# Filter layer of a graph network: nine unread bf16 products per batch, four buffers, softplus from the modulus, root by logarithm

## The chip, the cores and the metric

The program runs on one core of a Trainium2 chip. The metric is the device time of one execution in microseconds (us); lower is better. The clock of TensorE (PE) is granted by the chip at one of two levels, 1.2 and 2.4 GHz; the profile shows it as a share, 0.50 or 1.00, and below they are called the low and the high level.

## The reference, cut to what matters

50,000 nodes and 50,000 edges sorted by target pass through four layers, each followed by a residual sum and a normalisation over 64 features: two Chebyshev convolutions, a continuous-filter convolution (the layer that changes), an attention layer and a transformer layer.

```python
x = _layernorm(x + _L1_gnn_ref(x, edge_attr_48, edge_attr_64, ...))
# in _L1_gnn_ref, BETA = 0.5, THRESHOLD = 14:
h = softplus_b(rbf @ W1 + b1) @ W2 + b2
ef = (edge_f @ W3 + b3) @ W4 + b4
m = new_node[src] * h + ef
out = jax.ops.segment_sum(m, dst, num_segments=n_nodes)
```

## The kernel before, in words

`build` (from L2678 on) calls a setup and five layer functions one after the other; `window_filter` is the third, from about 1780 to 2705 us of the span. The nodes are cut into 500 tiles of S = 100; each tile has a window of K = 128 edges. U = 5 tiles make a batch, WB = 100 batches make the layer. What happens to a batch b:

- SP loads five 112-row pieces of the transposed edge features (`stackT`, L1397) and the tile's own node rows (`left`, L1402). POOL gathers source rows with five indirect transfers (`rows`, L1418).
- PE multiplies the 48 radial features by W1 (`radial`, `pZ`, L1440). VectorE (DVE) takes min(z, 14) into `low` (L1526), ScalarE (ACT) takes Exp (L1477) and Ln (L1479) of it, DVE takes max(low, z) into `soft` (L1534).
- PE multiplies `soft` by W2 (`filters`, `pH`, L1457; `soft` is the stationary side) and `stackT` by the folded weights (`features`, `pE`, L1448). DVE forms rows * pH + pE (`messages`, L1517 and L1519) and the one-hot matrix (`hot`, L1540).
- PE adds the messages of each target (`sums`, `pG`, L1467). DVE adds `left` (`z`, L1550) and takes mean and variance (`stats` L1554, `mv` L1558). After every second batch it takes the inverse root of ten variances per row in twelve small steps (L1563 to L1574), and ACT writes ten normalised tiles (L1487) and stores them (L1490).

The engines work in order, each through its own list. The list is made by `stagger`: some steps are written out at both ends and a hardware loop of two batches stands between. In a step, PE does radial of the next batch, filters of this one, sums of the one before, features of the next. Every tile exists twice, chosen by the parity of the batch; `pZ` exists once, and `pG` twice. All products are float32. PE's queue for a batch is `radial`, `filters`, `sums`, `features`; in the trace a float32 product appears as two records.

`pool_dma_sem` gives every layer semaphores of its own for the gathers; they are waited for at L1517 and in the two later layers.

Of the kernel before, what the change touches and what calls it, by code (L numbers as in the profile page):

```python
# [123 lines left out]
class Program:  # L124
    def __init__(self, nc, a, out, keep):
        self.nc, self.a, self.out = nc, a, out
        self.count = 0
        self.raised, self.taken, self.keep = {}, {}, keep

# [9 lines left out]
    def pool_dma_sem(self, name):  # L139

        self.count += 1
        return self.keep.enter_context(self.nc.semaphore(f"{name}_{self.count}"))

# [1185 lines left out]

def window_filter(k, x, out):  # L1330
# [3 lines left out]
    B0 = 3  # L1334
    UK = U * K
    FEATURES = D + R
    with k.stage() as ctx:
        rows = sb(ctx, "rows", [K, 2, U, D])
        s_rows = [k.pool_dma_sem("s_rows") for _ in range(2)]
        stackT = sb(ctx, "stackT", [2 * D, 2, UK])  # L1340
# [4 lines left out]
        left = sb(ctx, "left", [S, 2, U, D])  # L1345
        z = sb(ctx, "z", [S, 2, U, D])
        y = sb(ctx, "y", [S, 2, U, D])
        stats = sb(ctx, "stats", [S, U, 6])
        mv = sb(ctx, "mv", [S, 2 * U, 2])
        var = sb(ctx, "var", [S, 2 * U])  # L1350
        rstd = sb(ctx, "rstd", [S, 2 * U])
        shift = sb(ctx, "shift", [S, 2 * U])
        e = sb(ctx, "e", [S, 2 * U])
        p = sb(ctx, "p", [S, 2 * U])
# [13 lines left out]
        pG = [ps(ctx, "pG", [S, 512]) for _ in range(2)]  # L1368
        names = ("s_w", "s_w34", "s_fold", "s_we", "s_one", "s_two", "s_v", "s_Z", "s_E", "s_H", "s_G", "s_soft", "s_used", "s_msg", "s_hot",
                 "s_Gused", "s_rstd", "s_y", "s_mv", "s_out", "s_tick", "s_low", "s_exp", "s_ln")  # L1370
        (s_w, s_w34, s_fold, s_we, s_one, s_two, s_v, s_Z, s_E, s_H, s_G, s_soft, s_used, s_msg, s_hot,
         s_Gused, s_rstd, s_y, s_mv, s_out, s_tick, s_low, s_exp, s_ln) = (sem(ctx, n) for n in names)
        s_in, s_left = ([sem(ctx, n) for _ in range(2)] for n in ("s_in", "s_left"))
        banks = ((0, slice(0, B0 * K), slice(0, B0 * K)), (1, slice(0, (U - B0) * K), slice(B0 * K, UK)))
        view = lambda t: t[:, 0:U * D].rearrange("e (u d) -> e u d", d=D)
        pair = lambda r: out.rearrange("(j i) d -> i j d", i=S)[:, bass.ds(r * (2 * U), 2 * U), :]
        with nc.Block() as block:

            @block.sync
            def _(sp):  # L1380
# [12 lines left out]
                def load(b, starts):  # L1393
                    if b >= 2:
                        sp.wait_ge(s_E, b - 1)
                    for u, start in enumerate(starts):
                        sp.dma_start(stackT[0:FEATURES, b % 2, u * K:(u + 1) * K], a["edge_T"][:, bass.ds(start, K)]).then_inc(s_in[b % 2], 16)  # L1397

                def load_left(b):
                    if b >= 2:  # L1400
                        sp.wait_ge(s_Gused, b - 1)
                    sp.dma_start(left[:, b % 2, :, :], nodes(x, b)).then_inc(s_left[b % 2], 16)  # L1402
                load(0, begins(0))
                load(1, begins(1))
                for b in range(WB):
                    load_left(b)
                    if b + 2 < WB:
                        load(b + 2, begins(b + 2))
# [3 lines left out]
            def _(pool):  # L1412
                for b in range(WB):
                    if b >= 2:
                        pool.wait_ge(s_used, b - 1)
                    for u in range(U):
                        t = b * U + u
                        pool.indirect_dma_start(rows[:, b % 2, u, :], None, x,  # L1418
                                                bass.IndirectOffsetOnAxis(ap=k.w_src[:, t:t + 1].bitcast(U32), axis=0)).then_inc(s_rows[b % 2], 16)

            @block.tensor
            def _(pe):
# [5 lines left out]
                pe.matmul(pG[0][0:1, 0:D], b3[:, :], w4[:, :], start=True, stop=False)  # L1428
                pe.matmul(pG[0][0:1, 0:D], k.ones[0:1, 0:1], b4[:, :], start=False, stop=True).then_inc(s_w34, 1)
# [4 lines left out]
                def radial(b, h, r):  # L1434
                    pe.wait_ge(s_in[h], r * (16 * U) + 16 * U)
                    if begun(b):
# [1315 lines left out]
```

## Time and profile before

| | us |
|---|---|
| median of three runs | 5508.38 (5493.11 to 5509.08) |
| the profiled execution | 5480.64 |
| its span | 5475.3 |
| filter layer, first `radial` to the end of the last `sums` | 1795.30 to 2694.85 |
| PE busy in the span | 4535.4 (83%) |
| DVE busy | 3798.0 (69%) |
| POOL busy | 3134.6 (57%) |
| ACT busy | 1374.5 (25%) |

The busy shares are averages over layers with different limits, so each layer is read by itself. The page also has a row with the granted clock of PE in 40 slices of some 137 us each; the filter layer covers the slices 14 to 20.

### The profile page before, as it was taken

What the parts mean: (1) busy time and instruction counts of PE and PEld (TensorE: products, weight loads), DVE (VectorE), ACT (ScalarE), POOL (GpSimd) and SP (SyncE); (2) the same over time, 40 slices, a digit from 0 to 9 for tenths busy, and PEclk for the clock granted to TensorE, in tenths of its full rate; (3) what the DMA queues carried; (4) which work ended last, traced back from release to release, by engine and by line L of the source; (5) the groups of instructions that cost most, each with busy time, mean ns of one, the idle gap of its engine ahead of it and who ended that gap; (6) DMA issues with size and microseconds to landing.
All of it is one profiled execution on the core that took longest, in us unless ns stands there. A gap on an engine that the chain in (4) does not pass through costs nothing. (4 is left out here: it accounts for less than half of the span.)

```text
span 5475.3 us, 74520 instructions
## 1 busy us (share of the span) xinstructions
PE 4535.4 (83%) x19353; PEld 3726.0 (68%) x19353; DVE 3798.0 (69%) x10880; ACT 1374.5 (25%) x3257; POOL 3134.6 (57%) x2805
## 2 busy tenths in 40 slices
PE   7929999889998899999667777488888888888882
PEld 4518999888887677777567777366666666666662
DVE  8854445477777566666667778357777777777786
ACT  0001111111111233333223333232322223222221
POOL 0017777676665555555477777246655565656643
PEclk9965555555555555555555555565555555555555
DMA  4033444333333333333334443211111111111110
GB/s 99 0 111 77 86 88 85 78 80 80 78 78 72 73 77 81 78 78 80 78 86 93 98 97 89 49 37 38 39 32 37 38 35 39 33 33 40 36 24 12
DMA packets 776336, 348.18 MB, mean 64 GB/s; under 512 B 664079, under 2 KB 723179, under 8 KB 773639
## 3 DMA queue, kind: packets, MB, share of 16 engines
q1 hardware_dynamic: 441027, 197.74, 15.0%
q0 software_dynamic: 82112, 84.18, 8.4%
q10 hardware_dynamic: 253000, 64.01, 5.4%
q8 instruction: 77, 1.26, 0.1%
q14 instruction: 120, 0.98, 0.1%
HBM read 255.81 MB, written 89.86 MB: 63 GB/s over the span
## 5 line engine op out<-in xcount | busy, mean ns | idle before, releaser
L1098 POOL DMA_INDIRECT rows<-scaled,w_src x1000 | 954.8, 955 | 408.0 <-issue 301.2
L1418 POOL DMA_INDIRECT rows<-x,w_src x500 | 475.6, 951 | 447.8 <-DVEq L1518 303.0
L1659 POOL DMA_INDIRECT rows<-x,w_src x500 | 561.6, 1123 | 180.8 <-issue 151.2
L2076 PE MATMUL pY<-wyv,rowsT 67*128 67x387 f32 x1000 | 643.5, 793 | 0.0
L2015 POOL DMA_INDIRECT rows<-x,w_src x500 | 558.0, 1116 | 142.6 <-issue 141.0
L2022 POOL TENSOR_TENSOR cen<-cen,gamma 100x1280 f32<-100x1280 f32 x75 | 252.7, 3370 | 640.5 <-DVE cen L2329 640.4
L2099 PE MATMUL pO<-vw,hot 128*100 128x192 f32 x1000 | 417.9, 519 | 73.2 <-DVE vw L2291 66.5
L1244 PE MATMUL pA<-hot,rows 128*64 128x100 f32 x2000 | 380.5, 376 | 77.8 <-DVE hot L1293 63.6
L2263 DVE TENSOR_TENSOR prod<-pY,xd 128x390 f32<-128x390 f32 x250 | 140.2, 561 | 411.5 <-ACT value L2161 411.4
L2076 PEld LDWEIGHTS pY<-wyv,rowsT 67*128 67x128 f32 x1000 | 306.0, 312 | 146.0 <-issue 128.7
L2100 PE MATMUL pO<-ws,xT 65*100 65x192 f32 x1000 | 396.6, 497 | 0.0
L1244 PEld LDWEIGHTS pA<-hot,rows 128*64 128x64 f32 x2000 | 322.8, 224 | 106.5 <-issue 97.3
L1257 PE MATMUL pC<-wa,aT 64*100 64x64 f32 x2000 | 381.2, 374 | 0.0
L1276 ACT ACTIVATE aT<-pA 64x500 f32<-64x500 f32 x200 | 116.1, 580 | 1011.8 <-PE pA L1244 1011.8
L1253 PE MATMUL pB<-wx,xT 65*100 65x64 f32 x2000 | 361.2, 367 | 0.0
L1257 PEld LDWEIGHTS pC<-wa,aT 64*100 64x100 f32 x2000 | 343.9, 276 | 23.2
L1253 PEld LDWEIGHTS pB<-wx,xT 65*100 65x100 f32 x2000 | 356.4, 286 | 0.5 <-issue 0.5
L2067 PEld LDWEIGHTS pD<-xg,hotT 100*128 100x128 f32 x1000 | 239.8, 312 | 151.3 <-issue 148.6
L1293 DVE TENSOR_SCALAR hot<-iota_s,w_rel,w_weight 128x100 f32<-128x100 f32 x1000 | 274.5, 355 | 98.0 <-DVE y L1308 50.5
L1672 PE MATMUL pE<-er,hotT 100*128 100x1 f32 x1000 | 217.3, 349 | 115.6 <-DVE hotT L1780 115.6
L2099 PEld LDWEIGHTS pO<-vw,hot 128*100 128x100 f32 x1000 | 238.2, 267 | 105.6 <-DVE vw L2291 81.6
L1672 PEld LDWEIGHTS pE<-er,hotT 100*128 100x128 f32 x1000 | 213.0, 325 | 121.6 <-DVE hotT L1780 95.5
(289 smaller groups left out, 9220.4 us busy)
## 6 DMA issues: line engine op xcount, KB each, us to landing
hotT<-rel_rows SPq DMA_DIRECT2D x100, 500.0 KB
stackT<-in_edge_T_dram SPq DMA_DIRECT2D x500, 56.0 KB
rows<-x,w_src POOLq DMA_INDIRECT x1500, 2.7
rows<-scaled,w_src POOLq DMA_INDIRECT x1000, 2.6
xin<-in_x_dram ACTq DMA_DIRECT2D x100, 125.0 KB
hidden<-y SPq DMA_DIRECT2D x100, 125.0 KB
scaled<-y SPq DMA_DIRECT2D x100, 125.0 KB
xin<-hidden ACTq DMA_DIRECT2D x100, 125.0 KB
```

The costliest lines, as they stand in the source:

```text
L1098: pool.indirect_dma_start(self.rows[:, h, u, 0:D], None, self.table, bass.IndirectOffsetOnAxis(ap=self.k.w_src[:, t:t + 1].bitcast(U32), a ...
L1244: ins = pe.matmul(pA[h][:, u * S:(u + 1) * S], g.rows[:, h, u, :], hot[:, h, u, :], start=True, stop=True)
L1253: pe.matmul(pB[:, u * D:(u + 1) * D], xT[:, h, u * S:(u + 1) * S], wx[:, :], start=True, stop=True)
L1257: ins = pe.matmul(pC[:, u * D:(u + 1) * D], aT[:, h, u * S:(u + 1) * S], wa[:, :], start=True, stop=True)
L1293: ins = dve.tensor_scalar(hot[:, h, u, :], k.iota_s[:, :], k.w_rel[:, t], k.w_weight[:, t], ALU.is_equal, ALU.mult)
L1418: pool.indirect_dma_start(rows[:, b % 2, u, :], None, x, bass.IndirectOffsetOnAxis(ap=k.w_src[:, t:t + 1].bitcast(U32), axis=0)).then_inc( ...
L1659: pool.indirect_dma_start(rows[:, b % RB, u, :], None, x, bass.IndirectOffsetOnAxis(ap=k.w_src[:, t:t + 1].bitcast(U32), axis=0)).then_inc ...
L1672: ins = pe.matmul(pE[b % 2][:, u:u + 1], hotT[:, b % 2, u * K:(u + 1) * K], er[:, b % 2, u:u + 1], start=True, stop=True)
L2015: pool.indirect_dma_start(rows[:, q % RQ, u, 0:D], None, x, bass.IndirectOffsetOnAxis(ap=k.w_src[:, t:t + 1].bitcast(U32), axis=0)).then_i ...
L2076: ins = pe.matmul(pY[p % 2][:, i, 0:Y3 + HD], rowsT[:, t // Q % 2, t % Q, :], wyv[:, :], start=True, stop=True)
L2099: pe.matmul(pO[:, i * HD:(i + 1) * HD], hot[:, p // UP % 2, t % UT, :], vw[:, p % 2, i, :], start=True, stop=False)
L2100: ins = pe.matmul(pO[:, i * HD:(i + 1) * HD], xT[:, t // Q % 2, t % Q, :], ws[:, :], start=False, stop=True)
```

## The change

Only `window_filter` does other work; the two later layers get a base count added to the waits for their gathers, because the gather semaphores are now shared and keep counting.

1. After `filters`, after `sums` and after `features` PE does three bf16 products of 512 columns on a tile of ones, into a bank that nobody reads: nine per batch (`keep_busy`).
2. The loops are written out in full on PE, ACT and DVE, in a new order.
3. `rows`, `stackT` and `left` get four buffers instead of two, `z` three pairs; `pG` falls from two banks to one.
4. Softplus: ACT takes the modulus of z out of `pZ`, then Exp of its negative, then Ln(1 + .); DVE forms max(z, 0) + that in one instruction. The minimum on DVE goes.
5. The inverse root: ACT takes Ln and Exp(-0.5 .), DVE does one Newton step (five small steps per two batches, and the variance). ACT normalises one batch per step, three steps later than before.

```diff
+def keep_busy(pe, bank, ones, n):
+    for _ in range(n):
+        pe.matmul(bank[:, :], ones[:, 512:512 + K], ones[:, 0:512], start=True, stop=True)
...
-    B0 = 3
+    RB, SB, LB = 4, 4, 4
...
+        busy = sb(ctx, "busy", [K, 512 + K], BF16)
...
-        pG = [ps(ctx, "pG", [S, 512]) for _ in range(2)]
+        pG = ps(ctx, "pG", [S, 512])
+        pF = ps(ctx, "pF", [K, 512])
...
-                stagger(pe, WB, (1, radial), (0, filters), (-1, sums), (1, features))
+                pe.wait_ge(s_one, 4)
+                for st in range(-1, WB + 1):
+                    if 0 <= st < WB:
+                        filters(st)
+                        keep_busy(pe, pF, busy, 3)
+                    if st + 1 < WB:
+                        radial(st + 1)
+                    if 0 <= st - 1:
+                        sums(st - 1)
+                        keep_busy(pe, pF, busy, 3)
+                    if st + 1 < WB:
+                        features(st + 1)
+                        keep_busy(pe, pF, busy, 3)
...
-                    act.wait_ge(s_low, b + 1)
-                    act.activation(low[:, :], low[:, :], ACT.Exp).then_inc(s_exp, 1)
+                    act.wait_ge(s_Z, b + 1)
+                    if b:
+                        act.wait_ge(s_soft, b)
+                    act.activation(low[:, :].rearrange("d (i e) -> d i e", i=2), pZ[:, :, 0:HK], ACT.Abs).then_inc(s_abs, 1)
+                    act.wait_ge(s_abs, b + 1)
+                    act.activation(low[:, :], low[:, :], ACT.Exp, scale=-1.0).then_inc(s_exp, 1)
...
+                def root(g):
+                    act.wait_ge(s_var, g + 1)
+                    act.activation(rstd[:, g % 3, :], var[:, g % 3, :], ACT.Ln).then_inc(s_lnv, 1)
+                    act.wait_ge(s_lnv, g + 1)
+                    act.activation(rstd[:, g % 3, :], rstd[:, g % 3, :], ACT.Exp, scale=-0.5).then_inc(s_rstd, 1)
...
+                for st in range(-1, WB + 5):
+                    if st + 1 < WB:
+                        softplus(st + 1)
+                    if st % 2 and 0 <= (st - 3) // 2 < WB // 2:
+                        root((st - 3) // 2)
+                    if 0 <= st - 4 < WB:
+                        normalise(st - 4)
...
-                    for i, c, t in banks:
-                        ins = dve.tensor_tensor(soft[0:D, h, t], low[:, t], pZ[:, i, c], ALU.max)
-                    ins.then_inc(s_soft, 1)
+                    dve.scalar_tensor_tensor(soft[0:D, b % 2, :].rearrange("d (i e) -> d i e", i=2), pZ[:, :, 0:HK], 0.0,
+                                             low[:, :].rearrange("d (i e) -> d i e", i=2), ALU.max, ALU.add).then_inc(s_soft, 1)
...
-                stagger(dve, WB, (0, one_hots), (1, minimum), (0, message), (1, softplus), (-1, combine))
+                for st in range(-1, WB + 5):
+                    if 0 <= st < WB:
+                        message(st)
+                        one_hots(st)
+                    if st % 2 == 0 and 0 <= (st - 4) // 2 < WB // 2:
+                        polish((st - 4) // 2)
+                    if 0 <= st - 1 < WB:
+                        combine(st - 1)
+                    if st + 1 < WB:
+                        softplus(st + 1)
```

The order of two engines shows it best. PE in a step of the middle before: `pH` is `filters`, `pG` `sums`, `pE` `features`, `pZ` `radial` of the batch after.

```order
L1457 MATMUL pH<-w_148,soft 128x64 x5
L1467 MATMUL pG<-messages,hot 100x64 x5
L1448 MATMUL pE<-we,stackT 128x64 x5
L1440 MATMUL pZ<-stackT,w_147 64x384
L1440 MATMUL pZ<-stackT,w_147 64x256
```

PE in the same step of the change; `pF` is the bank that nobody reads.

```order
L1471 MATMUL pH<-w_146,soft 128x64 x5
L1346 MATMUL pF<-busy 128x512 x3
L1456 MATMUL pZ<-stackT,w_145 64x320 x2
L1480 MATMUL pG<-messages,hot 100x64 x5
L1346 MATMUL pF<-busy 128x512 x3
L1463 MATMUL pE<-we,stackT 128x64 x5
L1346 MATMUL pF<-busy 128x512 x3
```

`radial` now stands between `filters` and `sums`, and three groups of products have come in. DVE in a step of the middle before, an odd one without the root:

```order
L1540 TENSOR_TENSOR hot<-iota_s,w_rel 128x500
L1526 TENSOR_SCALAR low<-pZ 64x384
L1526 TENSOR_SCALAR low<-pZ 64x256
L1517 TENSOR_TENSOR messages<-rows,pH 128x320
L1519 TENSOR_TENSOR messages<-messages,pE 128x320
L1534 TENSOR_TENSOR soft<-low,pZ 64x384
L1534 TENSOR_TENSOR soft<-low,pZ 64x256
L1550 TENSOR_TENSOR z<-pG,left 100x320
L1554 BN_STATS stats<-z 100x6 x5
L1558 BN_AGGR mv<-stats 100x2 x5
```

DVE in the change, in a step with a Newton step:

```order
L1561 TENSOR_TENSOR messages<-rows,pH 128x320
L1563 TENSOR_TENSOR messages<-messages,pE 128x320
L1575 TENSOR_TENSOR hot<-iota_s,w_rel 128x500
L1599 TENSOR_TENSOR e<-rstd 100x10
L1600 TENSOR_TENSOR e<-e,var 100x10
L1601 TENSOR_SCALAR e<-e 100x10
L1602 TENSOR_TENSOR rstd<-rstd,e 100x10
L1603 SCALAR_TENSOR_TENSOR shift<-mv,rstd 100x10
L1585 TENSOR_TENSOR z<-pG,left 100x320
L1588 BN_STATS stats<-z 100x6 x5
L1591 BN_AGGR mv<-stats 100x2 x5
L1569 SCALAR_TENSOR_TENSOR soft<-pZ,low 64x640
```

The two minima are gone, `soft` is one instruction and stands last, behind `z`, `stats` and `mv`. On ACT the changed layer has one load of function tables, at its start, as before.

## Rows read from the trace of the kernel before

**Rows 1.** Page, part 2: PEclk is TensorE's granted clock in 40 equal slices, in tenths.

```profile
PEclk9965555555555555555555555565555555555555
```

**Rows 2.** Busy time of stretches: stretch, us, PE, PEld, DVE, ACT, POOL (instructions), PEclk, DMA, GB/s.

```profile
35.00:305.00 270.00, 270.00 (x800) 148.54 (x798) 236.03 (x782) 0.00 (x0) 0.00 (x0) 1.00 0.10 24
1795.00:2695.00 900.00, 846.86 (x3400) 674.66 (x3400) 593.45 (x2367) 309.69 (x690) 466.13 (x490) 0.50 0.37 78
```

**Rows 3.** Timeline of PE: first step, one step early in the stage, last sums.

```profile
1795.30 2.36 PE L1440 MATMUL pZ<-stackT,w 49*64 49x384 f32 x4 [7.94 <-DMA stackT<-in_edge_T_dram]
...
1808.12 2.36 PE L1440 MATMUL pZ<-stackT,w 49*64 49x384 f32 x4 [0.17 <-issue]
...
1810.41 2.40 PE L1457 MATMUL pH<-w,soft 65*128 65x64 f32 x10
...
1812.60 1.87 PE L1467 MATMUL pG<-messages,hot 128*100 128x64 f32 x10
...
1814.27 2.34 PE L1448 MATMUL pE<-we,stackT 128*128 128x64 f32 x10
...
1816.54 0.90 PE L1440 MATMUL pZ<-stackT,w 49*64 49x384 f32 x1
...
2692.95 1.90 PE L1467 MATMUL pG<-messages,hot 128*100 128x64 f32 x10 [2.15 <-DVEq L1520]
```

**Rows 4.** Timeline of PE in the first Chebyshev layer: pC at both levels, an idle time.

```profile
431.86 1.93 PE L1257 MATMUL pC<-wa,aT 64*100 64x64 f32 x10
...
622.37 1.09 PE L1257 MATMUL pC<-wa,aT 64*100 64x64 f32 x10
...
624.79 1.46 PE L1244 MATMUL pA<-hot,rows 128*64 128x100 f32 x10 [1.33 <-DMA rows<-scaled,w_src]
```

**Rows 5.** Busy time of 2 us around the second of them.

```profile
622.00:624.00 2.00, 1.46 (x16) 1.26 (x14) 1.00 (x4) 0.00 (x0) 1.70 (x2) 1.00 0.72 148
```

**Rows 6.** Timeline of PE in the transformer layer: two idle times.

```profile
3602.64 0.30 PE L2110 MATMUL pX<-ident,logits 128*60 128x128 f32 x1 [0.60 <-DVE logits L2266]
...
3613.04 0.36 PE L2118 MATMUL pX<-ident,al 60*128 60x60 f32 x1 [3.10 <-DVE al L2282]
```

**Rows 7.** Busy time of stretches around these two.

```profile
3583.00:3610.00 27.00, 26.21 (x151) 21.24 (x149) 14.95 (x34) 11.56 (x30) 13.77 (x19) 1.00 0.33 67
...
3612.00:3614.00 2.00, 0.96 (x3) 0.82 (x4) 1.97 (x5) 0.22 (x1) 1.60 (x2) 0.50 0.09 16
```

**Rows 8.** Timeline of PE in the setup: the histogram's products.

```profile
34.45 270.76 PE L349 MATMUL deg<-oht,ohp 125*125 125x400 f32 x800 [16.46 <-DVE oht L326]
```

**Rows 9.** Timeline of VectorE, part of a step of the filter layer.

```profile
2199.33 0.49 DVE L1519 TENSOR_TENSOR messages<-messages,pE 128x320 f32<-128x320 f32 x1 [0.15 <-DVE messages L1517]
...
2201.15 0.47 DVE L1550 TENSOR_TENSOR z<-pG,left 100x320 f32<-100x320 f32 x1
...
2201.88 0.73 DVE L1554 BATCH_NORM_STATS2 stats<-z 100x6 f32<-100x64 f32 x5 [0.26 <-DVE z L1550]
...
2202.77 0.45 DVE L1558 BATCH_NORM_AGGREGATE mv<-stats 100x2 f32<-100x6 f32 x5 [0.15 <-DVE stats L1554]
```

**Rows 10.** Groups by line and form, filter layer: busy us, mean ns | idle before, releasers.

```profile
L1418 POOL DMA_INDIRECT rows<-x,w_src x490 | 466.1, 951 | 422.6 <-DVEq L1518 303.0 <-issue 119.5
...
L1477 ACT ACTIVATE low<-low 64x640 f32<-64x640 f32 x100 | 73.7, 737 | 594.4 <-DVE low L1526 594.4
...
L1534 DVE TENSOR_TENSOR soft<-low,pZ 64x384 f32<-64x384 f32 x100 | 54.6, 546 | 52.8 <-ACT low L1479 51.8 <-DVE messages L1519 1.0
...
L1534 DVE TENSOR_TENSOR soft<-low,pZ 64x256 f32<-64x256 f32 x100 | 40.5, 405 | 0.0
...
L1540 DVE TENSOR_TENSOR hot<-iota_s,w_rel 128x500 f32<-128x500 f32 x100 | 68.0, 680 | 43.5 <-DVE mv L1558 30.9 <-DVE shift L1574 12.2
...
L1566 DVE TENSOR_TENSOR e<-e,var 100x10 f32<-100x10 f32 x49 | 8.3, 170 | 1.7
```

**Rows 11.** The same view of the attention layer: its gathers.

```profile
L1659 POOL DMA_INDIRECT rows<-x,w_src x485 | 542.3, 1118 | 147.8 <-issue 146.9 <-DVE ra L1822 0.9
```

More of the change, by code:

```diff
@@ L128, in __init__ @@
         self.raised, self.taken, self.keep = {}, {}, keep
+        self.gathered = []
     def sem(self, ctx, name):
@@ L142, in pool_dma_sem, with gather_sems @@
         return self.keep.enter_context(self.nc.semaphore(f"{name}_{self.count}"))
+    def gather_sems(self, raised):
+        sems, base = [], []
+        for i, n in enumerate(raised):
+            if i == len(self.gathered):
+                self.gathered.append([self.keep.enter_context(self.nc.semaphore(f"s_gathered_{i}")), 0])
+            sems.append(self.gathered[i][0])
+            base.append(self.gathered[i][1])
+            self.gathered[i][1] += n
+        return sems, base
     @contextmanager
@@ L1491, in _, with normalise @@
-                stagger(act, WB, (1, softplus), (-2, finish))
+                def root(g):
[3 more added lines that the diff above has]
+                    act.activation(rstd[:, g % 3, :], rstd[:, g % 3, :], ACT.Exp, scale=-0.5).then_inc(s_rstd, 1)
+                def normalise(b):
+                    g, i = divmod(b, 2)
+                    act.wait_ge(s_scale, g + 1)
+                    if i == 0 and g:
+                        act.wait_ge(s_out, 16 * g)
+                    for u in range(U):
+                        n = i * U + u
+                        ins = act.activation(y[:, i, u, :], z[:, g % 3, i, u, :], ACT.Identity, bias=shift[:, g % 3, n:n + 1], scale=rstd[:, g % 3, n:n + 1])
+                    ins.then_inc(s_y, 1)
+                    if i == 1:
+                        act.wait_ge(s_y, b + 1)
+                        act.dma_start(pair(g), y[:, :, :, :].rearrange("i h u d -> i (h u) d")).then_inc(s_out, 16)
@@ L1497, in _ @@
                 dve.memset(soft[D:D + 1, :, :], 1.0).then_inc(s_one, 1)
+                dve.memset(busy[:, :], 1.0).then_inc(s_one, 1)
                 dve.wait_ge(s_w, 8 * 16)
@@ L1518, in message @@
+                    link(dve.tensor_tensor(m, rows[:, b % RB, :, :], view(pH[b % 2]), ALU.mult))
                     dve.sem_inc(s_used, 1)
-                    c.link(dve.tensor_tensor(m, m, view(pE[h]), ALU.add))
-                    dve.sem_inc(s_msg, 1)
-                    c.end()
-                def minimum(b, h, r):
-                    dve.wait_ge(s_Z, b + 1)
-                    for i, c, t in banks:
-                        ins = dve.tensor_scalar(low[:, t], pZ[:, i, c], 14.0, None, ALU.min)
-                    ins.then_inc(s_low, 1)
@@ L1626, in attention @@
         s_rel = [sem(ctx, "s_rel") for _ in range(2)]
-        s_rows = [k.pool_dma_sem("s_rows") for _ in range(RB)]
+        s_rows, base = k.gather_sems([16 * B * len(range(i, NBATCH, RB)) for i in range(RB)])
         s_x = [sem(ctx, "s_in") for _ in range(XB)]
```

195 lines of the change are left out of this document (84 added, 111 removed).

## The prediction

> **What bounds the layer now.** I read the page's clock row first, then the busy times by stretch, then PE's timeline in the layer. The clock row shows 5 tenths over nearly the whole program [rows 1]. In the filter layer PE is busy 846.86 of 900 us, and the granted clock is 0.50 throughout [rows 2]. Early in the layer PE goes through `radial`, `filters`, `sums` and `features` without a pause: from one `radial` to the next 16.54 - 8.12 = 8.42 us, of which `radial` takes 2.29, `filters` 2.19, `sums` 1.67, `features` 2.27 by their starts [rows 3]. From the first `radial` to the end of the last `sums` 2694.85 - 1795.30 = 899.6 us pass, 9.0 per batch [rows 3]. So PE at the low level is the bound, and a change of the other engines' work alone can win at most 0.6 us per batch, 60 us.
>
> The gathers come next. A gather takes 0.951 us of POOL and 0.30 us of issue behind it (119.5 us in 392 cases), so five take 6.28 us [rows 10]: no batch can be shorter, whatever PE does.
>
> **Does the clock rise?** The whole effect hangs on this. Being busy doesn't raise it: the layer, 94% busy, has 0.50. The setup, with products of 400 columns one behind the other, has 1.00 over 270 us [rows 2, 8]. In the transformer layer, whose products have 387 and 192 columns among short ones, the high level was held for 27 us in one piece [rows 7]. In the Chebyshev layer, with products of 64 and 100 columns like those here, it comes for moments only [rows 4, 5]. In these rows the high stretches are those with long products; of the products of the filter layer only `radial` is long, and it uses 49 rows of the array [rows 3]. The change puts products of 512 columns on all 128 rows into three places of each batch, one of them between `sums` and `features`, which also use 128 rows. I take it that the clock rises within the first batches.
>
> The Trainium skill (TensorE: Matmul & The Clock Gate, Why this matters for your kernels) advises to keep TensorE continuously busy and without long gaps to get the full clock. By that rule the layer should be at the high level already and the nine products would be pure cost; the trace disagrees, with 0.50 at 94% busy. What follows does not use the rule.
>
> Does it hold? PE's idle times tell. An idle time of 0.60 us lay inside the held piece [rows 6, 7]; one of 3.10 us ended it; one of 1.33 us was enough in the Chebyshev layer [rows 4]. So the idle time per batch decides, and I work it out below: 0.6 us. That is at the edge, and I expect single falls.
>
> **Costs at the high level, per batch.**
>
> *PE's own products.* The same ten records take 1.93 us at the low and 1.09 us at the high level, their tail included [rows 4]; start to start I halve the four figures: 1.15 + 1.10 + 0.84 + 1.14 = 4.2 us.
>
> *The nine products.* No row has a bf16 product. A record of 400 columns takes 270.76 / 800 = 0.338 us at the high level [rows 8], so 512 columns would take 0.43 us if the record were of the same kind, and 0.87 as the two records of a float32 product. Half a record, 0.22, is my lower bound, for an operand of half the width. At 2.4 GHz 0.338 us are 811 clocks, two per column of the record; I take one per column for bf16, the value of 0.22 us (an estimate from this row): nine cost 2.0 us, and 3.9 at the low level. The upper bound stays for the rivals. The Trainium skill (TensorE: Matmul & The Clock Gate, Back-to-back issue gap) gives for an isolated bf16 product of 512 columns some 216 ns warm; by it the nine would cost 1.9 us; no run here shows it yet.
>
> PE's work is then 4.2 + 2.0 = 6.2 us at the high level, 8.4 + 3.9 = 12.3 at the low one.
>
> *The chain that sets the period.* `soft` of batch b ends; then PE does `filters` (1.10), three products (0.66), `radial` of b+1 (1.15) and `sums` of b-1 to its end (1.87 x 1.09/1.93 = 1.06): 3.97 us. Only then can DVE do `z` (0.47), pause 0.15 for one count behind it (0.26 for two, as now), `stats` (0.73), `mv` (0.45), 1.85 us with small gaps [rows 9], and behind that, in its order, `soft` of b+1. `soft` as one instruction of 640 columns: the two forms now take 0.546 for 384 and 0.405 for 256 columns [rows 10], 1.1 ns per column more; so 0.83 (0.95 if it were their sum, 0.74 at least, as ACT's pass over 640 takes [rows 10]). With four hand-overs, 0.1 us in all, 6.8 us.
>
> What hides beside it: `messages` (0.47 + 0.15 + 0.49), `hot` (0.68) and in every second step five small instructions of 0.17 [rows 9, 10], under 2.9 us, lie in the time from the end of `filters` to the end of `sums`, also 2.9 us. ACT's chain (three passes of 0.74 [rows 10]) starts after `radial`, at 2.9 + 0.3, ends at 5.5, and `z`, `stats`, `mv` end at 5.9: covered, by 0.4 us; were that gone, each 0.1 us more would go on the period. The removed minima and seven of the twelve root steps lay on DVE beside PE's work and are worth nothing by themselves. ACT's twenty normalised tiles and the roots move into its idle time (594.4 us before L1477 now [rows 10]). The four buffers let gathers and loads run three batches ahead, so POOL at 6.28 us stays below the period. The base counts in the later layers cost nothing: the waits have the same place.
>
> *Sum.* 100 x 6.8 = 680 us. The idle time of PE is 6.8 - 6.2 = 0.6 us. A batch at the low level is bound by PE, 12.3 us, 5.5 more; I choose six of these in a hundred, the first ones included: 33 us. 713 us against 899.6 saves 187. The tail is some 3 us shorter, with one Newton step in place of twelve steps. The profiled execution would go from 5480.64 to 5291 us. The median shown is 27.7 us above the profiled execution; with that, **5318 us**.
>
> **Rivals.**
>
> *The clock stays low, or falls back most of the time: slower.* For it speaks that nothing in this layer ever raised it [rows 2], that 8.4 of the 12.3 us of a batch at the low level would still be the products of now, and that the idle time is at the edge [rows 4, 6]. Against it speaks the transformer's held piece [rows 7]. PE is then the bound with 12.3 us per batch: 1230 us, 330 more, 5840 us. It decides where 6.8 + 5.5 p exceeds 9.0, so from 40 low batches in a hundred on the change is a loss. Chance 0.10 for a loss over 0.3%.
>
> *Half and half: no change.* 35 to 43 low batches give 872 to 917 us, 5480 to 5525 us. Chance 0.03. The same time comes if the modulus made ACT reload its tables twice per batch; the built list has one load in the layer, so I give that no chance of its own.
>
> *A bf16 product costs a full record, 0.43 us.* PE's work is 4.2 + 3.9 = 8.1 us and binds: 8.3 x 100 = 830 us, some 70 us saved, 5440 us. Nothing speaks for it but the lack of a row. Chance 0.05.
>
> *The gathers bind.* If DVE and ACT are quicker than my sum, POOL's 6.28 us are the period, and the idle time of PE vanishes, with it the falls: 628 + 12 for the first and last steps, 260 us saved, 5250 us. Chance 0.10. If instead gathers stretch to 1.118 us, as in the attention layer [rows 11], five take 7.1 us: 715 us and falls on top, 5340 to 5380, inside the main case.
>
> **How the numbers follow.** Main case 0.72: 5318 us, with its own range 5270 to 5400 (no falls at all: 5285; 20 low batches in a hundred: 5395). With the gathers' case and the bf16 case the range 5255 to 5440 holds 0.85; I leave out the rest. A difference under 0.3%, 17 us, is about what a measurement of this kernel can't tell from none. Faster by more: 0.72 + 0.05 + 0.10 = 0.87; the same 0.03; slower 0.10.
>
> **What would show it.** In the profile after, the filter layer should have a granted clock of 0.9 or more, with PE's products at half their length; 900 bf16 products some 0.22 us apart; a period of 6.8 us in which DVE waits for `sums` before `z`, and POOL waits for DVE. It would be wrong if the clock row shows 5 in the slices of the layer, if the bf16 products stand 0.43 us apart at clock 1.00, or if the period is set by ACT (DVE idle before `soft`, released by ACT) rather than by `sums`.

## The result and the profile after

| | before | after |
|---|---|---|
| median, us | 5507.99 (5493.11 to 5509.08, 4 runs) | 5461.26 (5415.71 to 5492.27, 4 runs) |
| ratio | | 0.9915, 95% interval 0.9886 to 0.9943 |
| profiled execution, its span | 5480.64, 5475.3 | 5492.27, 5486.9 |
| filter layer, first `radial` to end of last `sums` | 899.6 | 2673.09 - 1795.11 = 878.0 |
| transformer layer, first gather to the end | 1994.9 | 2023.7 |

The change is faster by 47 us, where the prediction had 190. The clock row of the page of the changed kernel, where [rows 1] had 5 in every slice of the layer:

```profile
PEclk9965555555555677788555555555555555555555
```

In the filter layer (slices 14 to 20) the clock rises, but its slices have 5 to 8 tenths. Busy times by stretch of the changed kernel, cut where the level changes; columns as in [rows 2]:

```profile
1800.00:1868.00 68.00, 67.11 (x235) 44.83 (x238) 23.39 (x86) 16.46 (x31) 33.13 (x35) 0.50 0.30 64
1869.00:1957.00 88.00, 81.61 (x527) 54.68 (x534) 55.45 (x219) 47.80 (x108) 57.75 (x61) 1.00 0.46 102
1958.00:2022.00 64.00, 63.12 (x230) 43.48 (x233) 24.38 (x101) 23.30 (x54) 27.07 (x29) 0.50 0.27 58
2023.00:2110.00 87.00, 80.53 (x522) 54.21 (x531) 54.83 (x218) 47.89 (x108) 57.11 (x61) 1.00 0.46 102
```

The level alternates: some 88 us high, some 64 us low, with the same work. By the starts of `sums` in PE's timeline, a batch of 8.2 us holds the rise, 11 go by at the high level, mostly at 7.02 and 7.11 us in turn, one of 7.1 to 7.3 us holds the fall, and 5 or 7 take 12.07 us. Of the 100 batches 31 lie wholly at the low level and six more hold a rise. The prediction had six in all. In the low stretches PE is busy 99% of the time, in the high ones 93%.

A step at the high level, PE's timeline of the changed kernel (in brackets the idle time before, and what ended it), which answers to [rows 3]:

```profile
1904.72 1.33 PE L1471 MATMUL pH<-w,soft 65*128 65x64 f32 x10 [0.53 <-DVE soft L1569]
1905.89 0.81 PE L1346 MATMUL pF<-busy 128*128 128x512 bf16 x3
1906.63 1.29 PE L1456 MATMUL pZ<-stackT,w 49*64 49x320 f32 x4
1907.85 1.10 PE L1480 MATMUL pG<-messages,hot 128*100 128x64 f32 x10
1908.78 0.81 PE L1346 MATMUL pF<-busy 128*128 128x512 bf16 x3
1909.43 1.22 PE L1463 MATMUL pE<-we,stackT 128*128 128x64 f32 x10
1910.49 0.81 PE L1346 MATMUL pF<-busy 128*128 128x512 bf16 x3
1911.75 1.33 PE L1471 MATMUL pH<-w,soft 65*128 65x64 f32 x10 [0.45 <-DVE soft L1569]
```

The same step on DVE, which answers to [rows 9]:

```profile
1908.98 0.49 DVE L1585 TENSOR_TENSOR z<-pG,left 100x320 f32<-100x320 f32 x1 [1.18 <-PE pG L1480]
1909.62 0.74 DVE L1588 BATCH_NORM_STATS2 stats<-z 100x6 f32<-100x64 f32 x5 [0.15 <-DVE z L1585]
1910.39 0.45 DVE L1591 BATCH_NORM_AGGREGATE mv<-stats 100x2 f32<-100x6 f32 x5
1910.88 0.82 DVE L1569 SCALAR_TENSOR_TENSOR soft<-pZ,low 64x640 f32<-64x640 f32 x1
```

The chain is the one that was forecast: `filters`, products, `radial`, `sums` to 1908.95, then `z`, `stats`, `mv`, `soft`, then `filters` again at 1911.75. Its length is 7.03 us. And this is how the level falls, same view:

```profile
1954.11 1.33 PE L1471 MATMUL pH<-w,soft 65*128 65x64 f32 x10 [0.44 <-DVE soft L1569]
1955.27 0.81 PE L1346 MATMUL pF<-busy 128*128 128x512 bf16 x3
1956.02 1.48 PE L1456 MATMUL pZ<-stackT,w 49*64 49x320 f32 x4
1957.43 1.93 PE L1480 MATMUL pG<-messages,hot 128*100 128x64 f32 x10
```

`radial` stretches from 1.29 to 1.48 us, `sums` from 1.10 to 1.93. The idle time ahead is 0.44 us, no longer than in the steps before, which held the level. Groups by line of the filter layer, after (busy us, mean ns | idle before, releasers), which answer to [rows 10]:

```profile
L1435 POOL DMA_INDIRECT rows<-x,w_src x489 | 464.8, 951 | 375.9 <-DVEq L1562 255.8 <-issue 120.2
L1471 PE MATMUL pH<-w,soft 65*128 65x64 f32 x1000 | 162.1, 322 | 29.9 <-DVE soft L1569 29.9
L1569 DVE SCALAR_TENSOR_TENSOR soft<-pZ,low 64x640 f32<-64x640 f32 x100 | 81.6, 816 | 17.9 <-ACT low L1508 16.2
L1504 ACT ACTIVATE low<-pZ 64x640 f32<-64x640 f32 x100 | 69.7, 697 | 489.1 <-PE pZ L1456 489.1
L1585 DVE TENSOR_TENSOR z<-pG,left 100x320 f32<-100x320 f32 x100 | 49.2, 492 | 156.4 <-PE pG L1480 156.4
```

DVE waits for `sums` before `z` and POOL waits for DVE, as forecast; ACT binds nowhere but for 16.2 us in all.

The layer is 21.6 us shorter in these two traces, and the profiled execution still 11.6 us longer, because the transformer layer, which nothing touches, took 28.8 us more, and the stretch between the two 4.7 us more. The last experiment looks at that.

### The profile page after: what moved, and what is told of

The parts are those of the page before. It is cut to its first block and busy times, and to the rows that moved or that the text cites. A ratio compares the mean times of both kernels' runs of the same rounds, so it can differ in the third digit from the quotient of the medians.

```text
span 5486.9 us, 73233 instructions
## 1 busy us (share of the span) xinstructions
PE 4573.5 (83%) x20178; PEld 3653.0 (67%) x20253; DVE 3648.1 (66%) x10281; ACT 1463.8 (27%) x3457; POOL 3138.4 (57%) x2805
## 5 line engine op out<-in xcount | busy, mean ns | idle before, releaser
L2112 PE MATMUL pY<-wyv,rowsT 67*128 67x387 f32 x1000 | 663.8, 815 | 0.0
L1346 PE MATMUL pF<-busy 128*128 128x512 bf16 x825 | 291.3, 466 | 8.3 <-issue 5.7
```

Source lines behind the costliest of these rows:

```text
L1346: pe.matmul(bank[:, :], ones[:, 512:512 + K], ones[:, 0:512], start=True, stop=True)
L2112: ins = pe.matmul(pY[p % 2][:, i, 0:Y3 + HD], rowsT[:, t // Q % 2, t % Q, :], wyv[:, :], start=True, stop=True)
```

## Experiments

The prediction had let PE's idle time per batch decide whether the level holds. The runs ask what decides. Theory A of the expectations: it is the work on all 128 rows of the array that lies close together in PE's order; `sums`, `features` and the products have 128 rows, `filters` 65 and `radial` 49. Its rivals are spelled out in the expectations: the level goes by set times, by the number of products, by idle time, or by PE being busy.

All results first. The counts are the products behind `filters`, `sums`, `features`; "layer" is the filter layer as above, "clock" the granted clock from 1800 to 2450 us. Each ratio is against the runs of the kernel before on the same chip.

| run | counts | median, us | ratio, 95% interval | layer | clock |
|---|---|---|---|---|---|
| before | none | | 1 | 899.6 | 0.50 |
| the change | 3, 3, 3 | 5461.26 | 0.9915, 0.9886 to 0.9943 | 878.0 | 0.77 |
| no products | 0, 0, 0 | 5529.51 | 1.0069, 1.0049 to 1.0089 | 943.0 | 0.50 |
| two each | 2, 2, 2 | 5679.06 | 1.0329, 1.0307 to 1.0352 | 1079.5 | 0.50 |
| five last | 3, 3, 5 | 5317.1 | 0.9658, 0.963 to 0.9686 | 710.4 | 1.00 |
| off the chain | 0, 5, 5 | 5296.57 | 0.9632, 0.9616 to 0.9648 | 694.3 | 0.96 |
| other places | 0, 4, 5 | 5309.61 | 0.9632, 0.9589 to 0.9675 | 694.1 | 0.95 |
| before `radial` | 5, 2, 2 | 5802.98 | 1.0548, 1.0511 to 1.0585 | 1191.6 | 0.52 |
| filled with one row | 3, 3, 3 + 2 on one row | 5466.18 | 0.9922, 0.9892 to 0.9952 | 879.0 | 0.78 |
| all on one row | 3, 3, 5 on one row | 5981.23 | 1.0865, 1.0832 to 1.0898 | 1383.3 | 0.50 |
| old order | 0, 5, 5 | 5513.0 | 1.0012, 1.0002 to 1.0023 | 907.6 | 0.83 |
| four and six | 0, 4, 6 | 5291.56 | 0.9618, 0.9599 to 0.9637 | 685.7 | 0.98 |

### The change without its products

At all three places:

```diff
-                        keep_busy(pe, pF, busy, 3)
```

> The changed kernel without its nine products per batch; nothing else differs. Theory A (the products alone bring the high level, the rest of the change saves at most the pauses of the old order): the granted clock of the filter layer is 0.50 throughout, PE binds, the first radial to the end of the last sums takes 8.2 to 9.2 us per batch, 830 to 920 us in all (before 899.6, the change 878), and the whole run is within 1.5% of the kernel before. Rival B (the new order brings the gain, the products only cost): the layer takes less than 800 us at clock 0.50.

Slower than before, by 0.7%; layer 943.0 us, somewhat over what was expected. Busy times, and PE's `filters` in the groups by line (both 1800 to 2450 us):

```profile
1800.00:2450.00 650.00, 601.06 (x2342) 470.25 (x2342) 308.75 (x1225) 267.64 (x598) 331.08 (x349) 0.50 0.35 76
```

```profile
L1471 PE MATMUL pH<-w,soft 65*128 65x64 f32 x694 | 166.4, 427 | 48.9 <-DVE soft L1566 48.9
```

The level stays at 0.50 throughout, and PE now waits for `soft`, 48.9 us in 69 batches: with `sums` ahead of `z` ahead of `soft`, the new order's chain is longer than PE's own work even at the low level. The order, the buffers, the softplus and the root together win nothing by themselves; without the higher level there is no gain.

### Two products at each place

At all three places:

```diff
-                        keep_busy(pe, pF, busy, 3)
+                        keep_busy(pe, pF, busy, 2)
```

> Two products in each of the three places instead of three, six per batch. Theory A (how much full-width work stands in the step decides whether the level is raised and held): six are too few, the clock stays at 0.50 nearly throughout, a batch takes 12.07 - 3 x 0.43 = 10.8 us, the layer 1080 us, the run about 200 us slower than the change. Rival C (the chip grants the high level for a set time and takes it back for a set time, 88.7 and 64.9 us in the change, whatever the products are): high stretches of 88.7 us come here too, the clock is again near 0.75, the layer is not over 900 us.

Layer 1079.5 us, 10.79 per batch, never high:

```profile
1800.00:2450.00 650.00, 640.16 (x2358) 459.01 (x2402) 269.19 (x1066) 231.94 (x518) 290.27 (x306) 0.50 0.32 67
```

PE is busy 640 of 650 us, more closely than in the high stretches of the change, and has 0.50. Six products are pure cost. The level does not go by set times: in the change it is high for some 88 us at a time, here never.

### Five behind `features`

```diff
@@ behind features
-                        keep_busy(pe, pF, busy, 3)
+                        keep_busy(pe, pF, busy, 5)
```

> Five products instead of three behind features, eleven per batch: they fill the pause of 0.45 to 0.53 us that PE has before filters, and the chain from soft to soft is not longer. Theory A (the level is lost in the thin part of the step, the pause, filters on 65 rows and radial on 49): the pause is filled, the level holds once raised, clock 0.95 or more from the first rise on, period 7.06 us as now, layer 705 to 730 us, the run 130 to 170 us faster than the change. Rival C (set times): the stretches of 88.7 us high and 64.9 us low stay, the low batches cost 0.86 us more each, the layer takes about 900 us.

Layer 710.4 us, the period 7.02 and 7.10 as in the high stretches of the change, high from the first batch on:

```profile
1800.00:2450.00 650.00, 639.94 (x4054) 421.29 (x4123) 409.87 (x1624) 357.76 (x800) 440.22 (x464) 1.00 0.46 102
```

This is the layer that the prediction had forecast (713), with two products more. The two lie in the idle time before `filters` (PE's timeline of this run):

```profile
1919.80 1.22 PE L1463 MATMUL pE<-we,stackT 128*128 128x64 f32 x10
1920.86 1.24 PE L1346 MATMUL pF<-busy 128*128 128x512 bf16 x5
1922.20 1.33 PE L1471 MATMUL pH<-w,soft 65*128 65x64 f32 x10
```

So by this run alone the idle time could still be what decides.

### The same idle time filled on one row

```diff
@@ behind features
                         keep_busy(pe, pF, busy, 3)
+                        keep_busy(pe, pF, busy, 2, 1)
...
+def keep_busy(pe, bank, ones, n, rows=K):
...
+        pe.matmul(bank[:, :], ones[0:rows, 512:512 + K], ones[0:rows, 0:512], start=True, stop=True)
```

> The change with two more products behind features that use one row of the array, not 128: they take the same time, and so fill the same idle time before filters (0.45 to 0.53 us) as the two more of the run with five. Theory F (idle time decides, as the prediction had it): the level holds, layer 705 to 730 us, program 5310 to 5340 us. Theory A (the work on all rows decides, a product on one row counts like idle time): falls as with the change or more of them; high batches 7.06, low ones 12.07 + 2 x 0.43 = 12.93 us, with 25 to 60 low batches in a hundred: layer 850 to 1060 us, program 5450 to 5660 us.

PE's timeline at the high level and the busy times of this run:

```profile
1937.45 1.22 PE L1463 MATMUL pE<-we,stackT 128*128 128x64 f32 x10
1938.51 1.34 PE L1346 MATMUL pF<-busy 128*128 128x512 bf16 x5
1939.78 1.33 PE L1471 MATMUL pH<-w,soft 65*128 65x64 f32 x10
```

```profile
1800.00:2450.00 650.00, 644.06 (x3218) 405.25 (x3272) 326.24 (x1296) 284.61 (x636) 352.66 (x371) 0.78 0.37 81
```

The idle time is gone, as in the run before, and the level falls all the same, more often than in the change and for one to three batches each time: 0.78, layer 879.0. (The group of five carries the first one's form; two of them have one row.) This settles it against idle time: the two products fill the same gap for nearly the same time (the five take 1.34 us here and 1.24 in the run before), and on 128 rows the level holds, on one it doesn't.

### All eleven on one row

The run with five behind `features`, at each of its three places on one row (the first pair of lines stands at two of them):

```diff
-                        keep_busy(pe, pF, busy, 3)
+                        keep_busy(pe, pF, busy, 3, 1)
...
-                        keep_busy(pe, pF, busy, 5)
+                        keep_busy(pe, pF, busy, 5, 1)
```

> Three, three and five products as in the run that held the level, all eleven on one row of the array. Theory A: the level never rises; per batch 8.17 + 11 x 0.43 = 12.9 us or a little less, layer 1280 to 1310 us, program 5880 to 5910 us. Theory F (being busy without idle time decides): the level holds, layer 705 to 730 us, program 5310 to 5340 us.

```profile
1800.00:2450.00 650.00, 650.00 (x2110) 374.49 (x2109) 209.72 (x828) 180.25 (x401) 228.96 (x241) 0.50 0.25 52
```

PE has no idle time at all in 650 us and never rises. The period is 13.85 us, 0.95 more than expected. PE's timeline of this run:

```profile
2014.80 1.46 PE L1346 MATMUL pF<-busy 1*128 1x512 bf16 x3
2016.18 2.40 PE L1463 MATMUL pE<-we,stackT 128*128 128x64 f32 x10
2018.51 2.31 PE L1346 MATMUL pF<-busy 1*128 1x512 bf16 x5
```

`features` takes 2.33 us by its starts and three products 1.38; between products on 128 rows they take 2.02 and 1.28 (the rows of the run with five ahead of `radial`, below, show the first; in the change's low stretch three stand from 1971.22 to 1972.50).

### Nine products at other places

```diff
@@ behind filters, behind sums, behind features: 0, 4, 5
-                        keep_busy(pe, pF, busy, 3)
...
-                        keep_busy(pe, pF, busy, 3)
+                        keep_busy(pe, pF, busy, 4)
...
-                        keep_busy(pe, pF, busy, 3)
+                        keep_busy(pe, pF, busy, 5)
```

> Nine products as in the change, at other places: none behind filters, four behind sums, five behind features. Two theories. Theory A (the work on all 128 rows that lies close together decides; products behind filters lie on the chain soft - filters - radial - sums - z and stretch the step as well): the level holds nearly throughout, as with ten products at these two places (694.3 us); layer 680 to 710 us, program 5285 to 5315 us. Theory E (the number of products decides: nine are too few, ten or eleven are enough): falls as with the change's nine, 30 or more low batches, layer 830 to 900 us, program 5430 to 5500 us.

```profile
1800.00:2450.00 650.00, 631.79 (x3971) 444.43 (x4034) 418.52 (x1671) 367.37 (x822) 451.52 (x474) 0.95 0.47 104
```

The same nine, and the layer falls from 878 to 694.1 us; the program stands at 0.963 of before. The period is 6.37 and 6.84 us, with one step of some 8 us in every six to ten and a single one of 12.07. Two gains lie in one edit: the level holds, and the three products behind `filters`, which lay on the chain, are off it.

### Nine products, five of them ahead of `radial`

```diff
@@ behind filters, behind sums, behind features: 5, 2, 2
-                        keep_busy(pe, pF, busy, 3)
+                        keep_busy(pe, pF, busy, 5)
...
-                        keep_busy(pe, pF, busy, 3)
+                        keep_busy(pe, pF, busy, 2)
...
-                        keep_busy(pe, pF, busy, 3)
+                        keep_busy(pe, pF, busy, 2)
```

> Nine products as in the change, five behind filters and two each behind sums and features. Theory A: the products between filters and radial stand beside work on 64 and 49 rows, and sums and features keep too little beside them; the level falls more often than with three at each place, 60 or more low batches of 12.07 us, and the others are 0.4 us longer than the change's 7.06: layer 1000 to 1200 us, program 5600 to 5800 us, slower than before. Theory E (number decides): the same falls as the change, 36 or so low batches, layer 880 to 930 us, program 5480 to 5530 us.

Busy times, and a step on PE:

```profile
1800.00:2450.00 650.00, 637.80 (x2326) 431.59 (x2368) 245.82 (x972) 212.24 (x473) 267.04 (x281) 0.52 0.29 61
```

```profile
2102.34 2.23 PE L1463 MATMUL pE<-we,stackT 128*128 128x64 f32 x10
2104.36 1.06 PE L1346 MATMUL pF<-busy 128*128 128x512 bf16 x2
2105.22 2.23 PE L1471 MATMUL pH<-w,soft 65*128 65x64 f32 x10
2107.24 2.34 PE L1346 MATMUL pF<-busy 128*128 128x512 bf16 x5
2109.52 2.39 PE L1456 MATMUL pZ<-stackT,w 49*64 49x320 f32 x4
```

Layer 1191.6 us, 5.5% slower than before. The step is 12.07 us, the very work and length of a low step of the change and of the run before this one, only in another order, and it rises twice in the layer, for two batches each time. At equal work and equal busy time the place of the products decides: with the five between `filters` (65 rows) and `radial` (49 rows) the level stays low, with them beside `sums` and `features` (128 rows) it holds but for short falls. What the place changes is not taken apart further: the products are then also nearer to one another, and no run separates that from their nearness to the float32 work on 128 rows.

### Ten products, off the chain

```diff
@@ behind filters, behind sums, behind features: 0, 5, 5
-                        keep_busy(pe, pF, busy, 3)
...
-                        keep_busy(pe, pF, busy, 3)
+                        keep_busy(pe, pF, busy, 5)
...
-                        keep_busy(pe, pF, busy, 3)
+                        keep_busy(pe, pF, busy, 5)
```

> No product behind filters, five behind sums and five behind features, ten per batch. The three behind filters lie on the chain from soft to soft and cost 0.7 us of the period; here they stand where PE would wait or where only DVE's pace counts. Theory A: level held as in the run with eleven, the period 6.4 to 6.9 us (the gathers' 6.28 us are the floor), layer 675 to 695 us, 180 to 200 us faster than the change. Rival D (each of the three places is needed, since otherwise filters and radial stand together for over 2 us with few rows): the level falls every few batches, the layer takes 800 us or more.

Layer 694.3 us, period 6.52 and 6.84; a step of 8.18 us in about every fourteen, one of 12.5. As nine at the same two places.

### Four and six

```diff
@@ behind filters, behind sums, behind features: 0, 4, 6
-                        keep_busy(pe, pF, busy, 3)
...
-                        keep_busy(pe, pF, busy, 3)
+                        keep_busy(pe, pF, busy, 4)
...
-                        keep_busy(pe, pF, busy, 3)
+                        keep_busy(pe, pF, busy, 6)
```

> Ten products of the change's form, none behind filters, four behind sums, six behind features (the runs with 0, 5, 5 and 0, 4, 5 still had a step of about 8 us in every six to fourteen). Theory A: one product more close to features takes these away: no step over 7.3 us after the first ones, layer 675 to 690 us, program 5270 to 5300 us. Otherwise, the same short falls, 694 us, and program 5290 to 5310 us.

The shortest layer at 685.7 us and the lowest median, though the intervals of the three runs without products behind `filters` overlap, so their times do not rank them. The steps of 8.17 us did not go, so theory A failed in what it expected here, no step over 7.3 us: seven stand in the layer, one in every twelve to fourteen. Busy times of the layer, of 15 us ahead of one of them, and around it:

```profile
1800.00:2450.00 650.00, 645.90 (x4187) 451.25 (x4186) 423.53 (x1692) 372.25 (x833) 461.73 (x481) 0.98 0.48 105
```

```profile
1985.00:2000.00 15.00, 14.95 (x100) 10.56 (x100) 9.47 (x38) 7.97 (x18) 10.43 (x11) 1.00 0.52 111
```

```profile
2000.00:2001.00 1.00, 1.00 (x7) 0.55 (x5) 1.00 (x2) 0.44 (x1) 0.85 (x1) 0.87 0.61 114
2001.00:2002.00 1.00, 1.00 (x8) 1.00 (x8) 0.06 (x1) 0.97 (x2) 0.69 (x2) 0.50 0.48 105
2002.00:2003.00 1.00, 1.00 (x4) 0.39 (x3) 0.66 (x3) 0.94 (x4) 0.69 (x2) 0.50 0.01 0
2003.00:2004.00 1.00, 1.00 (x5) 0.69 (x3) 0.96 (x10) 1.00 (x4) 0.70 (x2) 0.50 0.16 33
2004.00:2005.00 1.00, 1.00 (x10) 1.00 (x10) 0.85 (x2) 0.79 (x3) 0.86 (x1) 0.93 0.20 41
```

Here the level is low for some 3 us and comes back at once; in the change a fall lasted five to seven batches. PE had 0.05 us of idle time in the 15 us ahead of it. So it falls without idle time too, and how soon it comes back is what separates these runs from the change. Counted behind `sums` and `features` alone, four products gave a clock of 0.50 and 0.52 (2, 2, 2 and 5, 2, 2), six 0.77, eight 1.00, nine 0.95, ten 0.96 and 0.98. The only run with no fall at all is the one with products at all three places, 3, 3, 5; whether its three behind `filters` or its number, eleven, makes that difference, no run separates.

### Products in the old order

The kernel before, with products behind `sums` and `features`:

```diff
-        pG = [ps(ctx, "pG", [S, 512]) for _ in range(2)]
+        pG = [ps(ctx, "pG", [S, 512])] * 2
+        pF = ps(ctx, "pF", [K, 512])
...
                     ins.then_inc(s_G, 1)
+                    keep_busy(pe, pF, busy, 5)
...
                     ins.then_inc(s_E, 1)
+                    keep_busy(pe, pF, busy, 5)
...
-                    if started(r):
-                        pe.wait_ge(s_Gused, b - 1)
+                    if begun(b):
+                        pe.wait_ge(s_Gused, b)
```

> The kernel before with ten products of ones, five behind sums and five behind features, and otherwise as it was (its minima, its Newton steps, its two buffers, its order radial, filters, sums, features); to have a bank for the products, the sums use one bank, not two. Theory A with the order as a part of the gain: the level rises as with ten products at these places in the new order, and then DVE binds, whose work per batch in the kernel before (hot 0.68, minima and maxima 0.55 and 0.41 each, messages 1.1, z to mv 1.85, half of twelve steps of 0.17) is 7.0 us without waits: period 7.3 to 8.4 us, layer 730 to 840 us, program 5330 to 5440 us. Theory O (the order is worth nothing, the products are all): 680 to 715 us, program 5280 to 5315 us. If the longer step lets the level fall: 12.5 us per low batch, layer over 900 us, program over 5500 us.

Busy times from 1800 to 2450 us, and the loads' effect on `radial` in the groups by line (1800 to 2400 us):

```profile
1800.00:2450.00 650.00, 581.02 (x3147) 392.58 (x3146) 427.30 (x1696) 221.96 (x494) 339.97 (x358) 0.83 0.36 77
```

```profile
L1449 PE MATMUL pZ<-stackT,w 49*64 49x384 f32 (+1 forms) x268 | 94.3, 476 | 53.3 <-DMA stackT<-in_edge_T_dram 40.6 <-DVE soft L1546 12.6
```

The level rises, and the layer takes 907.6 us, no gain. PE's own work would let a step take 6.58 us at the high level, as the first two do. Most of the others take 7.9 to 11.0 us, the longer ones mostly with a short fall in them (a step of 9.60 us has a clock of 0.82), and ten take 12.6 us at the low level. PE waits 40.6 us in 67 batches for the loads ahead of `radial`, of which this kernel keeps two buffers. DVE is busy 427 of 650 us, so its work alone isn't the bound that was expected; it waits longest for ACT to be done with the two buffers of `z` (1800 to 2400 us):

```profile
L1562 DVE TENSOR_TENSOR z<-pG,left 100x320 f32<-100x320 f32 x65 | 31.4, 484 | 78.4 <-ACT y L1498 78.4
```

So the rest of the change (order, buffers, softplus and root), worth less than nothing by itself, is what lets a high level pay: alone it gives 943.0, the products alone 907.6, both 685.7 to 694.3. The waits point at the buffers as much as at the order; which of the four it is, no run takes apart.

### More traces of both kernels as they are

> The changed kernel once more, for a second trace: if the spread of its times comes from the number of low batches, the layer's length differs from 878.0 us and, with the transformer layer's, makes up the difference of the spans; the number of low batches lies between 25 and 40 in a hundred. If the falls come at fixed batches, they come at the same ones.

> The kernel before, a second trace. In the traces so far the transformer layer, which nothing touches, took 1994.9 to 2001.1 us in four of five runs whose filter layer stayed low and 2013.5 to 2023.7 us in the eight whose filter layer was high for most of it. Theory S (two ways to start the transformer layer, chance of the execution): before shows the long form as well in one of these traces, with the span some 15 to 28 us longer, 5490 to 5505 us. Theory H (what the filter layer's clock gives is given back in the transformer layer): before always has the short form, 1994 to 2002 us, span 5470 to 5485 us.

> As the second trace of the kernel before: the long form of the transformer layer (2010 to 2024 us) in one of the two by theory S, the short form (1994 to 2002 us) in both by theory H.

> The changed kernel, a third trace: by theory S the short form of the transformer layer (1994 to 2002 us) may show; by theory H the long form (2013 to 2024 us). Filter layer, first radial to the end of the last sums, between 860 and 890 us with 28 to 40 low batches, if the two traces of it so far are typical; the shortest time measured (5415.71 us) then comes from something else.

| trace | execution, us | filter layer | transformer layer |
|---|---|---|---|
| before, first to third | 5480.64, 5497.21, 5489.23 | 899.6, 899.7, 899.7 | 1994.9, 2009.0, 2010.9 |
| after, first to third | 5492.27, 5480.76, 5490.73 | 878.0, 873.2, 872.9 | 2023.7, 2019.0, 2018.9 |

The low batches of the change are not the same ones from trace to trace, but the pattern is: 30 or 31 wholly low ones, most of them in five pieces that begin 18 or 20 batches apart. The layer is shorter by 22 to 27 us each time. The transformer layer is no fixed length in the kernel before either: its first trace, on which the prediction's sum stood, has the shortest. So theory H falls in its strict form; the spans of the other two traces bear out theory S half (5492.2 inside, 5484.5 below what was expected).

What the shortest have in common is in the traces: the level is high from 101 to 131 us behind the layer's first gather, the piece of [rows 7]. Of all 16 traces four have it (before's first, and the runs without products, with five ahead of `radial` and with all on one row), and they take 1994.9 to 2001.1 us, the other twelve 2009.0 to 2023.7. None of the nine traces whose filter layer was mostly high has it. All nine take longer, 2013.5 to 2023.7 us, than all seven others, 1994.9 to 2010.9; four of these seven run the changed code with other products or none, so it isn't the code. Some 15 us in the mean are lost again here when the filter layer is high, for a reason that no run shows.

Nor do the traces give the whole result. By them the two kernels take the same time (means 5489.0 and 5487.9 us); the 47 us come from executions without a trace (before 5493.11 to 5509.08, after 5415.71 to 5462.46). The granted clock of the change differs from execution to execution: 0.592 in the traced one, whose span is 5486.9 us, 0.597 and 0.598 in those of 5454.8 and 5457.3, 0.606 in that of 5412.8. So the shorter ones had the high level for longer. That they have fewer low batches in this layer would fit, since in this kernel the level is on the edge, but in which layer it was is not shown, and where the 47 us come from stays open.

## Why the prediction was wrong

**The clock rises in the first batches: right.** The rise comes in the fifth batch behind the first `sums` (in the sixth and the second in the other two traces), and without the products in none.

**"So the idle time per batch decides, … 0.6 us. That is at the edge, and I expect single falls": this is the step that failed.** The idle time was 0.45 to 0.53 us, less than in the piece of [rows 6, 7] that held, and the level fell every 18 batches or so. With the gap filled on one row it fell no less; with the gap filled on 128 rows it held; in the run with four and six it fell for a moment without a gap. [Rows 6, 7] had shown one idle time inside a held piece and one at the end of another; that the idle time ended it was an inference from two rows, and other work stood around each. Nor was the held piece a property of that work: the same 27 us of the transformer layer, as far behind its first gather, in the second and the third trace of the kernel before (columns as in [rows 2]):

```profile
3586.00:3613.00 27.00, 27.00 (x81) 20.97 (x81) 8.70 (x18) 7.22 (x16) 8.32 (x10) 0.50 0.17 29
```

```profile
3576.00:3603.00 27.00, 26.86 (x91) 21.11 (x90) 9.51 (x20) 7.89 (x18) 8.22 (x11) 0.57 0.17 30
```

PE is busy 27.00 and 26.86 us there, more than in the held piece (26.21), and the level is low throughout the one and for most of the other. What the runs showed in place of the idle time is that the rows and the place of the added products decide: filling the gap gave 1.00 on 128 rows and 0.78 on one, and the same nine products 0.52, 0.77 or 0.95 by their place.

**"I choose six of these in a hundred": the term that was mis-sized.** 31 batches were wholly low at 12.07 us, 5.0 over a high one: 155 us, and six rises and the falls some 8 more, where 33 stood. That is 130 of the 201 us between the forecast 5291 and the profiled 5492.27. The period took 26 (7.06 for 6.8 in a hundred batches), the transformer layer 28.8, the rest (16.5) is the first and last steps and what lies between the layer and the transformer layer, 4.7 us longer and not 3 shorter. On the way to the median the sum was lucky: it added 27.7 us for the median above the profiled execution, and the median lies 31.0 below it, so of the 201 us 143 show.

**The period: the form right, 0.26 us short.** `filters` 1.17, products 0.74, `radial` 1.22, `sums` to the end 1.10: 4.23 from 1904.72, where 3.97 stood. Each of the four took 0.04 to 0.08 us more than half the low level's starts, or the estimate for the products, had it. `z` to `mv` took 1.86 for 1.85, `soft` 0.816 (0.83).

**The bf16 product: right.** From three in 0.81 to five in 1.24 us, 0.215 each, the lower bound of 0.22 that was taken. The rival of 0.43 is out. The Trainium skill's figure for an isolated product (TensorE: Matmul & The Clock Gate, Back-to-back issue gap), 216 ns, agrees. A low batch was 12.07 for 12.3, since `features` and `filters` between such products are each some 0.2 us shorter than in [rows 3].

**What hides: right.** Gathers 951 ns as before, ACT no bound, one load of function tables. The gathers' rival would need the products off the chain: at 6.37 us a step there, POOL's 6.28 is nearly the bound.

**The rivals.** What happened comes nearest to "half and half", with a chance of 0.03 and a narrow band of 35 to 43 low batches: the layer's 878.0 us and the profiled 5492.27 lie in its ranges, the median of 5461.26 lies below. The main case reached up to 20 low batches in a hundred, so the 31 that were counted lay between two cases, where none stood. The bands were the mistake: holding and staying low are not the two natural outcomes with a sliver between them, as a regular alternation can fill all that lies between. The rival "stays low" was the right one for six products or for five ahead of `radial`. The prediction set the Trainium skill's advice to keep TensorE continuously busy (TensorE: Matmul & The Clock Gate, Why this matters for your kernels) aside on [rows 2]. The run on one row disagrees with the advice as well, busy 650 of 650 us at 0.50.

## What to carry to other kernels

Work that is added to raise TensorE's clock is worth what the layer's chain gives at the high level, and first that chain must be made short: the products and the rest of the change were each worth nothing alone and 3.7% together. In this kernel it paid to put such products off the chain and beside work that uses all 128 rows; the same nine gave 0.963, 0.9915 or 1.055 of the time by their place. A held piece in one trace is no rule: read the same stretch in a second trace before building on it. Read the granted clock by batches and not as a mean: 0.77 was an alternation of two levels.

## What was not expected of the hardware

- The level alternates in a regular pattern under the same work, in three traces of three: 13 batches from a rise to the next fall, the two that hold them included, then 5 or 7 low ones (3 once).
- Being busy does not raise the level (650 of 650 us busy on one row: 0.50), and single falls of 3 us come with 0.05 us of idle time in the 15 us ahead.
- The ten float32 records of `features` take 2.02 us by their starts between bf16 products on 128 rows, 2.27 without them [rows 3] and 2.33 between such on one row, all at the low level.
